# Expert layer: all sixteen gathers of a group issued ahead of the scales and roots of its four units

## The edit

GpSimd issues the gathers of units 0 to 3 (then 4 to 7) back to back, and only then starts on the scales and roots of these units. Before, it issued two units' gathers, scaled the first, issued the third unit's, scaled the second, and so on. Each of the four units of a group has now a semaphore of its own for its gathers. The arithmetic is unchanged.

```diff
-            f_got = [sem(f"f_got{k}") for k in range(2)]
+            f_got = [sem(f"f_got{k}") for k in range(4)]
...
                 def back_stats(u):
                     y = f_xn[:, TU * u:TU * u + TU, :]
-                    dve.wait_ge(f_got[u % 2], 16 * TU * (u // 2 + 1))
+                    dve.wait_ge(f_got[u % 4], 16 * TU * (u // 4 + 1))
...
                         pool.indirect_dma_start(f_xn[:, n, :], None, f_out[g],
                                                 bass.IndirectOffsetOnAxis(ap=f_pos[:, n:n + 1], axis=0))\
-                            .then_inc(f_got[u % 2], 16)
+                            .then_inc(f_got[u % 4], 16)
...
                 for g in range(GROUPS):
-                    gather(4 * g)
                     for u in range(4 * g, 4 * g + 4):
-                        if u % 4 != 3:
-                            gather(u + 1)
+                        gather(u)
+                    for u in range(4 * g, 4 * g + 4):
                         scale(u)
                         if u % 4:
                             s_rsqrt(pool, u - 1)
                     s_rsqrt(pool, 4 * g + 3)
```

## What the kernel has to compute

```python
# x: [16, 256, 128]; this layer: x = x + ffn(layernorm(x))
n = layernorm(x)                            # per token
e = argmax(n @ gate_w.T)                    # one of 8 experts
g = softmax gate value of e                 # f_tv in the kernel
y = gelu(n @ expert_w1[e]) @ expert_w2[e]   # 128 -> 256 -> 128
y = layernorm(g * y) * ln_gamma + ln_beta
x = x + y
# the next layer (L1 attention) begins with layernorm(x)
```

## Where the time went without the edit

| | us |
|---|---|
| time, median of 3 (1269.36 to 1273.34) | 1269.95 |
| profiled execution, its own time | 1269.83 |
| span of its profile | 1268.0 |
| TensorE matmul busy | 912.8 (72%) |
| VectorE busy | 659.9 (52%) |
| ScalarE busy | 403.4 (32%) |
| GpSimd busy | 318.7 (25%) |
| all 32 gathers, GpSimd busy | 32.4 (1013 ns each) |

### Profiler output for the unedited kernel

One profiled execution on the slowest core, in us unless ns is written; L12 is line 12 of the kernel. 1 busy time (PEld: TensorE's weight loads), 2 busy tenths in 40 slices (PEclk: granted clock), 3 DMA queues, 4 the chain that ended last, 5 costly groups with the idle time before them and its releaser, 6 DMA issues.

```text
span 1268.0 us, 18470 instructions
## 1 busy us (share of the span) xinstructions
PE 912.8 (72%) x6794; PEld 565.6 (45%) x6794; DVE 659.9 (52%) x2151; ACT 403.4 (32%) x618; POOL 318.7 (25%) x429
## 2 busy tenths in 40 slices
PE   5788888767616995576777665565527989989984
PEld 2344444656513674366766632222203444444443
DVE  3455563626565646633343455655524666666542
ACT  2566667222203542110101000000103555455442
POOL 2011124146262333442242301101111112221011
PEclk8889999878756876675776576786757999999987
DMA  9000001122110000000000000000022122222200
GB/s 354 19 2 1 2 10 51 51 79 82 31 26 3 1 1 1 0 1 1 1 1 1 1 0 1 0 0 1 9 97 72 61 74 65 67 75 64 85 11 17
DMA packets 41174, 44.91 MB, mean 35 GB/s; under 512 B 3413, under 2 KB 34261, under 8 KB 40661
## 3 DMA queue, kind: packets, MB, share of 16 engines
q1 hardware_dynamic: 38168, 39.09, 9.4%
q0 software_dynamic: 2048, 4.20, 1.1%
q10 hardware_dynamic: 864, 0.39, 0.1%
HBM read 26.76 MB, written 16.52 MB: 34 GB/s over the span
## 4 chain that ended last, share of the span: by engine, by line
PE 50%; DVE 23%; POOL 10%; issue 6%; ACT 4%; DMA 3%; SPq 2%; POOLq 0%; ACTq 0%; DVEq 0%
PE BANK L1787 6%; PE BANK L204 4%; DVE arena L1853 3%; PE BANK L2112 3%; PE BANK L296 2%; PE BANK L1611 2%; PE BANK L2088 2%; PE BANK L2094 2%; PE BANK L2070 2%; POOL z_mem L911 2%; DVE shared L2221 2%; PE BANK L1632 2%; SPq L2016 2%; PE BANK L2076 2%; DVE arena L370 2%
## 5 line engine op out<-in xcount | busy, mean ns | idle before, releaser
L2221 DVE TENSOR_REDUCE shared<-BANK 128x6 f32<-128x768 f32 x128 | 121.9, 954 | 108.6 <-PE BANK L2076 108.5
L348 ACT ACTIVATE shared<-BANK 128x1024 f32<-128x1024 f32 x128 | 125.3, 1025 | 83.2 <-PE BANK L279 82.8
L2340 ACT ACTIVATE z_mem<-BANK 128x768 f32<-128x768 f32 x128 | 103.3, 810 | 98.9 <-PE BANK L2094 97.6
L199 POOL TENSOR_TENSOR X<-X,tmp 128x512 f32<-128x512 f32 x32 | 40.0, 1265 | 283.5 <-DVE tmp L1853 157.4
L1787 PE MATMUL BANK<-e_M,xT 128*128 128x512 f32 x128 | 81.2, 786 | 38.8 <-DVE arena L1853 23.9
L2070 PE MATMUL BANK<-W 128*128 128x256 bf16 x256 | 55.1, 301 | 29.2 <-issue 22.8
L296 PE MATMUL BANK<-shared,arena 128*32 128x256 f32 x1024 | 73.9, 409 | 0.2 <-ACT shared L348 0.2
L1787 PEld LDWEIGHTS BANK<-e_M,xT 128*128 128x128 f32 x128 | 30.1, 250 | 86.9 <-DVE arena L1853 33.9
L188 ACT ACTIVATE xT<-BANK 128x512 f32<-128x512 f32 x16 | 9.6, 597 | 164.4 <-PE BANK L183 164.4
L2088 PE MATMUL BANK<-W 128*128 128x256 bf16 x256 | 51.7, 285 | 8.8 <-DVE tmp L2211 6.8
L183 PE MATMUL BANK<-W,xn 128*128 128x128 f32 x64 | 17.9, 435 | 52.6 <-DVE xn L176 51.4
(11 more groups left out here) (298 smaller groups left out, 1897.5 us busy)
## 6 DMA issues: line engine op xcount, KB each, us to landing
z_dramq<-arena SPq DMA_DIRECT2D x16, 192.0 KB, 2.4
z_dramk<-arena SPq DMA_DIRECT2D x16, 192.0 KB, 2.6
arena<-z_dramq SPq DMA_DIRECT2D x32, 96.0 KB
arena<-z_dramk SPq DMA_DIRECT2D x32, 96.0 KB
f_in<-f_none SPq DMA_DIRECT2D x2, 1472.0 KB, 23.2
arena<-f_in SPq DMA_DIRECT2D x10, 256.0 KB, 3.4
f_out<-arena SPq DMA_DIRECT2D x10, 256.0 KB, 2.4
W<-w_dram SPq DMA_DIRECT2D x1, 2291.5 KB, 11.4
```

Source lines behind the costliest of these rows:

```text
L348: act.activation(a_w[n % RING_W].rearrange("p r k s -> p (r k s)"), BANK[:, 2 * (n % 2):2 * (n % 2) + 2, :].rearrange("p b s -> p (b s)"), ...
L2221: dve.tensor_reduce(z_mx[S % 2][:, d, :, :], BANK[:, k:k + 2, 0:P + SEQ].rearrange("p r (m c) -> p r m c", m=3), AX.X, ALU.max).then_inc(z ...
L2340: act.activation(z_e[:, n % RING_E, :, :], BANK[:, k:k + 2, 0:P + SEQ], ACT.Exp).then_inc(z_exp, 1)
```

## Forecast, written ahead of the run

The prediction took the order of work on GpSimd and VectorE to set the time where the change acts. Its terms, 9.8 + 5.5 + 0.7 = 16.0 us slower, gave 1286.0 us, range 1282 to 1290.

## On the chip

The kernel now needs 1.3% more time.

| | before | after |
|---|---|---|
| time, median | 1271.64 us | 1289.93 us (1288.35 to 1290.25) |
| ratio, with its 95% interval | | 1.0131 (1.0086 to 1.0176) |
| profiled execution, its own time | 1269.83 us | 1288.35 us |
| span of its profile | 1268.0 us | 1286.5 us |

The change made the kernel slower by 1.3%, 18.3 us between the medians; the ratio's interval stands for 10.9 to 22.4 us. The before median is that of the runs taken beside the changed kernel and lies 1.7 us above the one shown earlier.

A forecast was written before the change was run, and what follows sets the result against it.

The forecast's parts named there:

- group 0 pays in full: Group 0: eight more gather issues ahead of unit 0's scale delay VectorE, blocks, stores and group 1's gathers by 9.8 us.
- VectorE, in program order, passes this wait to the blocks of group 1: Group 0: VectorE cannot pass unit 0's normalise before its scale, holding up evictions of group 1's blocks; part of +9.8 us.
- group 1 pays less: Group 1: unit 7's normalise for the next layer comes 5.5 us later, as gathers no longer stretch the early rounds.
- TensorE restarts slowly: After group 0's pause: evictions wait for TensorE 1.07 us instead of 0.55; 0.7 us added.
- nothing later absorbs it: Behind unit 7's normalise: the whole 16.0 us remains, since the next layer starts behind unit 7.
- the two waits: VectorE's waits for the first scales of groups 0 and 1: terms of +9.8 and +5.5 us.
- The way to the other side: Group 0: queued evictions hide the late scale, group 1 gains 2.6 us: 1267.3 us; chances 0.02 faster, 0.03 same.

## Looking back

### Why the prediction was right, but for one small term

The main cause is the one that was forecast: on GpSimd, the issues of eight more gathers, 9.8 to 10 us, stand in series ahead of the first scale of each group, and VectorE waits for that scale. In the trace its wait for unit 0 grew from 1.16 to 11.15 us. The kernel was forecast at 1286.0 us, 1282 to 1290, and measured at 1289.93. That is 0.07 us inside the upper bound, so that the total fell into the range owes something to luck; what bears the forecast out are the stretches where the change acts.

- That group 0 pays in full, +9.8 us: shown. The stretch from the first gather to unit 0's normalise went from 11.70 to 21.70 us; with the new order in group 0 alone it was 21.76.
- That VectorE, in program order, passes this wait to the blocks of group 1: shown. Where unit 0's normalise was put three blocks later in VectorE's program, it still began 21.73 us behind the first gather, but the price of the new order up to the next group's first gather fell from 9.8 to 5.9 us. The rest is still a wait of VectorE's, 6.47 us.
- That group 1 pays less, +5.5 us, because the gathers no longer stretch its early rounds (a round is VectorE's and GpSimd's work on one unit, 7.03 us): shown. The stretch from its first gather to unit 7's normalise went from 43.04 to 48.90 us; with the new order in group 1 alone it was 49.00, with a round of 7.06 us. Unit 4's scale came 9.9 us later behind the first gather (19.8 as against 9.85), and 4.1 us of that came back. Before, unit 4 needed 8.6 us from its scaled root to its normalise for the next layer, and unit 5 another 8.6, with waits of VectorE's for gathered rows (1.55 and 1.07 us) in them; after the change these were 6.05 and 7.06 us.
- That TensorE restarts slowly and costs 0.7 us: mis-sized, and no working was given for it. The stretch behind the pause grew by 0.22 us in the pair of traces, and with the new order in group 0 alone it was 45.43 us, no longer than without the pause (45.48 with the new order in group 1 alone, 45.67 with the four semaphores alone). TensorE did run at the slow clock behind the pause (granted clock 0.50 from 315 to 318 us), but at the same place before the change it was as slow, with a pause of only 3.35 us before it (0.51 from 300.6 to 303.5 us). Four matmuls of L757 took 1.06 us in either trace, where they took 0.61 at the fast clock. And VectorE had a unit's work in hand, 3.3 us from the normalise to the residual and 2.5 us of statistics, beside which TensorE's slower blocks ran: the evictions behind the pause waited 0.36 and 0.56 us for TensorE, and one at the same place before the change waited 0.44.

TensorE in the changed kernel, the last block before the pause and the first behind it:

```profile
300.13 0.70 PE L738 MATMUL BANK<-W,arena 128*128 x2
300.67 0.38 PE L748 MATMUL BANK<-W,arena 128*128 128x128 f32 x2
300.88 0.61 PE L757 MATMUL BANK<-W,arena 128*128 x4
314.80 0.45 PE L732 MATMUL BANK<-W,arena 128*128 128x128 f32 x1 [13.31 <-DVE arena L796]
315.04 1.20 PE L738 MATMUL BANK<-W,arena 128*128 x2
...
316.46 1.06 PE L757 MATMUL BANK<-W,arena 128*128 x4
```

And in the kernel before, behind unit 0's normalise:

```profile
299.85 0.30 PE L732 MATMUL BANK<-W,arena 128*128 128x128 f32 x1 [3.35 <-DVE arena L796]
...
300.96 1.06 PE L757 MATMUL BANK<-W,arena 128*128 x4
```

- That nothing later absorbs it: shown, as far as it can be told. The rest of the program behind unit 7's normalise took 879.29 us after the change and 881.85 before, but also 879.41 in the kernel that only had the four semaphores. The local sum is 16.08 us, as against 16.0 forecast, and the ratio gives 16.7 us (10.9 to 22.4). Two terms compensate in the local sum, 0.5 us too much for the restart and 0.6 us too little for the two waits. The 3.9 us between the forecast and the median do not show in the changed stretches: 1.7 us are the reference's, which was 1269.95 in the first runs and 1271.64 in all of them; the other 2.2 are within what the kernel varies in parts that were not edited.
- The way to the other side, evictions enough ahead of unit 0's normalise (`back(0)`) to hide the late scale, with 2.6 us gained in group 1, did not exist: VectorE ran two blocks' evictions (until 299.58 + 0.43) and then stood for 11.15 us. The 2.6 us have no working, and do not fit the forecast's own 9.8 - 5.5 = 4.3; 4.1 were measured.

That the gathers themselves are not what costs was shown too. With the gathers issued as densely, but the first scale put back between the eighth and the ninth gather, the changed region was 10.7 us shorter than in the changed kernel, of which 1.7 are TensorE's clock. The four semaphores alone gave a ratio of 0.9999 (0.9978 to 1.0020).

The "DMA Instruction — SWDGE (GPSIMD)" section of the Trainium skill's page "Perfetto Trace Analysis" says that the length the profiler shows for a DMA that GpSimd issues ends with its last descriptor written, not with the data's arrival. The traces agree: a gather lasts 0.95 us on GpSimd and lands 2.5 us after its issue (median). So the busy time of a gather is time taken from GpSimd's other work, which is the thing that this change put in series. The Trainium skill's page "DMA: Bandwidth & Descriptors", in "Issuing engines are not separate DMA queues", calls the time to initiate a DMA usually small beside the DMA itself. Here it is not: 1.24 us per gather (19.8 / 16) against 2.5 us to landing, and since arrivals overlap and issues do not, what the change costs is the time of the eight issues it moved ahead of the first scale; the measurement decides.

### What to carry to other kernels

Issuing gathers early was not free here, because the issuing engine had something behind them in its program that another engine waited for. Count the issue time of every gather that moves ahead of such an instruction, here 1.24 us each, and put the gathers of later units behind the scale that the next engine needs first. In a chain of two engines that work in program order, look at what stands behind the wait on the waiting engine: here three blocks of independent evictions and one unit's statistics, moved ahead of it, took back 3.9 of 9.8 us. A group without other work behind the wait pays less than the issue time, if its later rounds had themselves been stretched by the gathers between them (it paid 5.9 of 9.9 us here).

### What the runs showed of the hardware that was not expected

TensorE's granted clock shifts stretches that no edit touches. The stretch from unit 0's normalise to the first gather of group 1 was 46.93 and 47.15 us in the traces before and after, and 45.43 to 45.67 us in the three kernels that changed one group or the semaphores alone. The difference lies in its end, from the last normalise for the next layer to the first gather of group 1: 5.67 us in the first two, 3.83 to 4.10 in all six other kernels. TensorE has little to do there, and the chain to the gather goes through its last block. In the kernel before the granted clock was 0.50 from 334.99 to 343.11 us; with the new order in group 1 alone it was 0.74 from 335.43 to 341.72. The kernel before, TensorE, end of that stretch:

```profile
337.05 1.87 PE L689 MATMUL BANK<-W,z_mem 128*128 128x4 f32 x8 [0.85 <-ACT z_mem L714]
338.78 1.20 PE L757 MATMUL BANK<-W,arena 128*128 x4
```

The same two groups of instructions with the new order in group 1 alone:

```profile
336.99 1.05 PE L689 MATMUL BANK<-W,z_mem 128*128 128x4 f32 x8 [0.86 <-ACT z_mem L714]
337.90 0.69 PE L757 MATMUL BANK<-W,arena 128*128 x4
```

The first gather of group 0, with the same instructions ahead of it in each kernel, came between 284.48 and 291.28 us of the span in the eight traces. That spread of 6.8 us is larger than group 1's whole cost. The total spreads as widely within one kernel: the ten runs with the new order in group 1 alone took 1272.85 to 1283.88 us. The clock differs there too, ahead of everything that was changed. The two lines are one stretch of the program ahead of the change, from one GpSimd instruction (L445) to the next scatter (L897), with the same instructions in it; the granted clock is third from the end. The kernel before:

```profile
176.80:192.23 15.43, 12.65 (x140) 6.20 (x140) 8.59 (x22) 9.50 (x11) 3.54 (x4) 1.00 0.00 1
```

The changed kernel:

```profile
177.73:197.53 19.80, 17.02 (x140) 7.93 (x140) 8.59 (x22) 9.50 (x11) 3.53 (x4) 0.74 0.00 1
```

The same 140 matmuls took 12.65 us at a granted clock of 1.00 and 17.02 at 0.74, while the work of VectorE, ScalarE and GpSimd kept its length. This is 4.37 of the 4.98 us by which the first gather came later after the change. What decides the clock from one execution to the next stays open. So a local change of this size is read from the stretches between its own marks, and the total only confirms it.

Sixteen gathers in a row did not slow each other: one took 945 ns of GpSimd in the median, 957 before, and landed after 2.5 us, 2.6 before. As the next one was issued 1.24 us after it, about two were under way at a time (an estimate from these two numbers), so nothing here shows what sixteen at once would do.
